# Three buffers of routed rows, an earlier fourth gather, one load per expert and another order of setup in a two-layer attention and mixture-of-experts kernel

## The chip, the cores and the metric

The kernel runs on one NeuronCore of a Trainium2 chip. Its engines are TensorE (PE), VectorE (DVE), ScalarE (ACT), GpSimd (POOL) and SyncE (SP), and 16 DMA engines move data for them. The metric is the device time of one execution in microseconds (us); several runs are timed and the median counts. Beside them stands one execution taken with the hardware profiler, and all rows in this text are from it.

## What is computed

The reference holds 8 batches of 256 tokens of width 128 and adds four sublayers to them, each on the layer-normalised rows:

```python
x = x + xattn0(layernorm(x), ctx)                    # 16 heads of 8, 64 keys per batch
x = x + moe0(layernorm(x))   # 16 experts 128->256->128, relu, top 2, no capacity
x = x + xattn1(layernorm(x), ctx, ctx, masks)        # the same size, masked
x = x + moe1(layernorm(x))   # 8 experts 128->512->128, gelu, top 2, capacity 256
```

In `moe0` each token's two experts are weighted by a softmax over their two logits. In `moe1` a token counts for an expert only if it is among the first 256 that chose it, all first choices before all second ones.

## The kernel before

The order of each engine's instructions is written out by hand; engines wait for each other by named semaphores. There are four stages.

**Setup (to about 26 us).** SP (`block.sync`) and ACT (`block.scalar`) issue the loads. Keys and queries are split in three bfloat16 parts each (high, middle, low), and six pieces of 16 partitions, three high, two middle and one low, are laid under each other by SBUF-to-SBUF DMAs: `k_rows(0)` of SP fills `krep`, from which DVE makes the stacked keys `kst` (`keys(0)` for the batches 0 to 3, `keys(1)` for the others). For batch 0 ACT issues the six pieces of `qst` itself (`q_part`), for every later batch SP does (`q_rows`). ACT also makes `keep`, eight copies of a mask. DVE takes the row maxima (`maximum`), which PE transposes and ACT copies to `rm` (`maxima`) ahead of the transposed scores.

**Attention of either layer.** `steps` runs an order of stages over iterations `i`. In iteration `i` PE does the transposed scores and values of batch `i`, the scores of batch `i+1` and the queries of `i+2`; DVE normalises the rows to be routed (`rows_out`) of batch `i-1` and finds expert and rank (`slots`) of batch `i-2`. SP runs `q_rows(i+2)`, so the six pieces of `qst` stand between the query product of a batch and its scores.

**Experts of layer 0.** `send_first` on POOL scatters each batch's rows to DRAM with four indirect DMAs. Then 62 blocks of 128 rows (31 for each half of the batches, step `s` of a loop on PE, DVE and ACT) are loaded, multiplied and stored to `ys0`; PE's two products per block are `hidden` and `result`, and the hidden values are in `h0`. POOL's `gather(b)` brings a batch's result rows back to `yl[b % 4]`, which lies in the tensor `hT`; `h0` lies in the place of buffer 3, so

```python
if b == 3:
    pool.wait_ge(sem.by_ok, NB0)        # the last block is done
```

stands ahead of the fourth gather. Batches 0 to 2 are scaled and added to `x` within the blocks by DVE (`add_rows`, four multiply-adds). Batches 3 to 7 are scaled by ACT (`scale_rows`) and added by DVE (`add_scaled`). Batch 3's `scale_rows` stands between the last block and `maxima(1, 0)` on ACT; batch 4's stands in iteration 0 of layer 1, between the first and second `weights`. Gathers 4 to 7 also wait for the last store of `ys0` (semaphores `back`).

**Routing and experts of layer 1.** `send_second(b)` on POOL waits for `rows_out(1, b)` (semaphore `xl_ok`), copies the rows a second time and adds their numbers, waits for `slots(1, b)` and scatters with four indirect DMAs. The rows `xl` have two buffers, so `rows_out(b)` first waits until the scatter of batch `b-2` has landed (semaphores `sent`). When all scatters have landed, SP loads each of the 8 experts' windows of 256 rows in two DMAs, PE does the experts (`expert_x`, `expert_h`, `expert_y`), POOL scatters the results, and they are loaded, weighted, added and stored.

Of the kernel before, what the change touches and what calls it, by code (L numbers as in the profile page):

```python
# [13 lines left out]
P = 128  # L14
# [32 lines left out]
SKIP = 1 << 20  # L47

# [5 lines left out]
def tensors(nc, ctx):  # L54
# [80 lines left out]
    m.xl = sb("xl", [P, 2, 2, QT, ROW])  # L135
# [43 lines left out]
    m.h0 = m.hT[:, 1, 2 * F0:4 * F0].rearrange("p (n f) -> p n f", n=2)  # L179
# [10 lines left out]
def mixture_kernel(nc, a, out):  # L190
    with ExitStack() as ctx:
# [7 lines left out]
        sem.in_q = ctx.enter_context(nc.semaphore("in_q"))  # L199
        sem.in_l1 = ctx.enter_context(nc.semaphore("in_l1"))  # L200
# [107 lines left out]
        sent = [sems("sent_a", 2), sems("sent_b", 2)]  # L308
# [48 lines left out]
        def _(sp):  # L357
# [65 lines left out]
            for dst, src in ((m.iota_e[:], a["c_iota"]), (m.ids[:], a["c_ids"]), (m.padrow[:], a["c_pad"]),  # L423
                             (m.number[:], a["c_number"])):
                sp.dma_start(dst, src).then_inc(sem.in_place, 16)
# [66 lines left out]
            for done in sent[1]:  # L492
                sp.wait_ge(done, 16 * NT)
# [18 lines left out]
        def _(pe):  # L512
# [84 lines left out]
            def scores(L, b, u):  # L597

                n, t, g = B * L + b, u // 2, u % 2
                if u == 0:  # L600
# [3 lines left out]
                    pe.wait_ge(qst_in[n % 3], 16 * NP * (n // 3 + 1))  # L604
# [90 lines left out]
            def xl_transpose(L, b):  # L695
# [6 lines left out]
                for t in range(QT):  # L702
                    i = pe.transpose(PM[:, t * P:(t + 1) * P], m.xl[:, n % 2, 0, t, 0:D], m.ident[:])
# [200 lines left out]
        def _(dve):  # L904
# [1068 lines left out]
```

## Time and profile before

| | us |
|---|---|
| median of 3 timed runs | 378.68 (377.49 to 379.99) |
| the profiled execution, its own time | 375.6 |
| its span, first to last instruction | 373.7 |
| PE busy | 266.4 (71%) |
| DVE busy | 225.5 (60%) |
| ACT busy | 190.7 (51%) |
| POOL busy | 146.3 (39%) |
| mean granted TensorE clock | 0.877 of full |

All times on the axis are us from the first instruction. In a timeline row the first number is the start, the second the time from the first to the last of the merged instructions, then engine, line, operation, output and inputs; the bracket gives the idle time of the engine before it and what ended it. A chain row gives start, length and what the end of the program hung on there. SPq and ACTq are DMA issues of these engines. The clock is a share of full speed.

### The profile page before, as it was taken

What the parts mean: (1) busy time and instruction counts of PE and PEld (TensorE: products, weight loads), DVE (VectorE), ACT (ScalarE), POOL (GpSimd) and SP (SyncE); (2) the same over time, 40 slices, a digit from 0 to 9 for tenths busy, and PEclk for the clock granted to TensorE, in tenths of its full rate; (3) what the DMA queues carried; (4) which work ended last, traced back from release to release, by engine and by line L of the source; (5) the groups of instructions that cost most, each with busy time, mean ns of one, the idle gap of its engine ahead of it and who ended that gap; (6) DMA issues with size and microseconds to landing.
All of it is one profiled execution on the core that took longest, in us unless ns stands there. A gap on an engine that the chain in (4) does not pass through costs nothing.

```text
span 373.7 us, 7620 instructions
## 1 busy us (share of the span) xinstructions
PE 266.4 (71%) x2117; PEld 200.9 (54%) x2133; DVE 225.5 (60%) x896; ACT 190.7 (51%) x529; POOL 146.3 (39%) x175
## 2 busy tenths in 40 slices
PE   7367879888769889789899387888867303999200
PEld 3235546555438787668787165566645202899100
DVE  7649668888875676668666368999864440011161
ACT  3345746665435755456787257776644011555050
POOL 6014004444437403407600677054444570245460
PEclk9865989999978999999999979999997555999755
DMA  6794775575923435725643327444470013211291
GB/s 134 90 152 138 200 232 170 157 206 163 291 79 86 114 87 122 154 66 140 157 116 100 92 70 212 106 129 134 128 205 30 29 42 74 63 37 35 65 264 42
DMA packets 70600, 45.91 MB, mean 123 GB/s; under 512 B 8656, under 2 KB 67024, under 8 KB 70560
## 3 DMA queue, kind: packets, MB, share of 16 engines
q1 hardware_dynamic: 65408, 37.22, 38.4%
q0 software_dynamic: 3584, 7.36, 6.9%
q10 hardware_dynamic: 1568, 0.86, 1.4%
q8 instruction: 18, 0.29, 0.4%
q14 instruction: 22, 0.18, 0.2%
HBM read 21.92 MB, written 15.62 MB: 100 GB/s over the span
## 4 chain that ended last, share of the span: by engine, by line
PE 38%; DVE 20%; DMA 13%; issue 10%; SPq 5%; POOL 5%; ACT 4%; ACTq 1%; DVEq 1%; POOLq 0%
PE ps L802 8%; PE ps L811 7%; DMA qst<-ql 5%; SPq L419 5%; DVE mx L1006 4%; PE ps L878 4%; POOL xs L1824 3%; PE ps L887 3%; DMA xs<-xl,slot 3%; DVE xl L1209 2%; PE ps L792 2%; PE ps L595 2%; PE ps L614 2%; DVE x L1014 1%; DMA pi<-in_mask_Bx1x1xS_ik 1%
## 5 line engine op out<-in xcount | busy, mean ns | idle before, releaser
L1810 POOL DMA_INDIRECT xs<-xl,slot x32 | 31.5, 984 | 75.9 <-DVE slot L1171 68.6
L1728 ACT ACTIVATE hT<-ps,b 128x128 f32<-128x128 f32 x124 | 39.0, 364 | 23.7 <-PE ps L802 22.8
L1837 POOL DMA_INDIRECT hT<-ys,yrow x32 | 33.6, 1049 | 39.8 <-DVE yb L1457 21.8
L1641 ACT ACTIVATE pT<-ps 128x512 f32<-128x512 f32 x64 | 37.8, 592 | 20.7 <-PE ps L653 20.0
L1006 DVE TENSOR_REDUCE mx<-ps 128x8 bf16<-128x512 f32 x64 | 43.2, 684 | 7.5 <-PE ps L614 7.1
L1824 POOL DMA_INDIRECT xs<-xl,slot x32 | 31.8, 992 | 38.8 <-DVE slot L1171 27.7
L802 PE MATMUL ps<-xbT,w1b 128*128 128x128 f32 x248 | 39.9, 284 | 7.1 <-ACT xbT L1580 4.2
L811 PE MATMUL ps<-w,hT 128*128 x248 | 40.1, 284 | 1.3 <-ACT hT L1728 0.3
L802 PEld LDWEIGHTS ps<-xbT,w1b 128*128 128x128 f32 x248 | 32.7, 192 | 12.2 <-ACT xbT L1580 7.1
L653 PE MATMUL ps<-qst,kst 128*128 128x256 bf16 x128 | 35.4, 299 | 0.0
L811 PEld LDWEIGHTS ps<-w,hT 128*128 128x128 f32 x248 | 32.5, 191 | 4.6 <-issue 4.3
L1457 DVE TENSOR_TENSOR yb<-ps,b 128x128 f32<-128x128 f32 x62 | 18.1, 291 | 24.8 <-PE ps L811 22.1
L614 PE MATMUL ps<-kst,qst 128*128 128x128 bf16 x256 | 25.6, 233 | 8.2 <-DMA qst<-ql 5.4
L1580 ACT ACTIVATE xbT<-ps 128x128 f32<-128x128 f32 (+1 forms) x70 | 20.1, 288 | 18.4 <-PE ps L870 10.0
L1567 DVE TENSOR_TENSOR yb<-ps,b 128x128 f32<-128x128 f32 x16 | 3.9, 286 | 39.4 <-PE ps L887 39.4
L614 PEld LDWEIGHTS ps<-kst,qst 128*128 128x128 bf16 x256 | 19.9, 105 | 14.3 <-issue 7.4
L1911 POOL DMA_INDIRECT ys<-yb,xb x16 | 15.7, 979 | 26.7 <-DVE yb L1567 23.9
L1784 ACT ACTIVATE hT<-ps,b 128x256 f32<-128x256 f32 x32 | 14.3, 474 | 13.4 <-PE ps L878 13.4
L652 PE MATMUL ps<-mb,sel 128*128 128x256 bf16 x64 | 17.6, 298 | 4.8 <-ACT mb L1580 4.8
L1449 DVE COPY w1b<-w 128x256 f32 x62 | 18.6, 301 | 4.0 <-PE ps L802 1.6
L667 PE MATMUL ps<-pT,vb 128*32 128x256 f32 x256 | 18.0, 400 | 1.3 <-ACT pT L1641 1.2
L652 PE MATMUL ps<-rm,sel 128*128 128x256 bf16 x64 | 17.5, 297 | 1.1 <-DVE vb L962 1.1
(241 smaller groups left out, 617.6 us busy)
## 6 DMA issues: line engine op xcount, KB each, us to landing
w<-in_L_ffn_W SPq DMA_DIRECT2D x24, 256.0 KB
xb<-xs SPq DMA_DIRECT2D x62, 64.0 KB, 2.0
ys<-yb SPq DMA_DIRECT2D x14, 256.0 KB
qst<-qh SPq DMA_DIRECT2D x45, 64.0 KB, 2.5
xs<-hT SPq DMA_DIRECT2D x4, 512.0 KB, 5.3
w<-in_L_ffn_W SPq DMA_DIRECT2D x16, 128.0 KB
ys<-hT SPq DMA_DIRECT2D x4, 512.0 KB
w<-ys SPq DMA_DIRECT2D x8, 256.0 KB, 5.0
```

The lines of the kernel that those rows point to most:

```text
L614: i = mm(o[:, c * P:(c + 1) * P], m.qst[:, n % 3, 4 * g + c, t * P:(t + 1) * P], m.kst[:, b, 4 * g + c, :, :], start=(L == 0), stop=True, ...
L652: mm(o, m.sel[:, 2 * u + c, :], m.mb[:, b, :] if L else m.rm[:, n % 2, :], start=(c == 0), stop=False, skip_group_check=True)
L653: i = mm(o, m.kst[:, b, 2 * u + c, :, :], m.qst[:, n % 3, 2 * u + c, :], start=False, stop=True, skip_group_check=True)
L802: i = mm(to_bank(J)[:, g * P:(g + 1) * P], m.w1b[:, J % 2, g * P:(g + 1) * P], m.xbT[:, J % 2, 0:P])
L811: i = mm(to_bank(J)[:, F0:F0 + D], m.h0[:, J % 2, g * P:(g + 1) * P], m.w2_0[:, g, bass.ds(e * D, D)], start=(g == 0), stop=(g == 1))
L1006: dve.tensor_reduce(m.mx[:, n % 2, u // 2, 8 * (u % 2):8 * (u % 2) + 8], PA[u % 2][:].rearrange("p (h k) -> p h k", h=8), AX.X, ALU.max).t ...
L1580: return fn(o, i, ACT.Copy)
L1641: fn(m.pT[:, 2 * u:2 * u + 2, :].rearrange("p c q -> p (c q)"), PT_[u % 2][:], ACT.Exp, scale=SCALE).then_inc(sem.pT_ok, 1)
L1728: i = fn(m.h0[:, J % 2, g * P:(g + 1) * P], [PT_[0], PT_[1], PO][J % 3][:, g * P:(g + 1) * P], ACT.Relu, bias=m.b1_0[:, bass.ds(e, 1), g])
L1810: pool.indirect_dma_start(xs0[b // SPLIT], bass.IndirectOffsetOnAxis(ap=m.slot[:, 2 * b + t, k:k + 1], axis=0), m.xl[:, b % 2, 0, t, 0:D], ...
L1824: pool.indirect_dma_start(xs1, bass.IndirectOffsetOnAxis(ap=m.slot[:, 2 * b + t, k:k + 1], axis=0), xl[:, k, t, :], None, bounds_check=E1N ...
L1837: pool.indirect_dma_start(m.yl[:, b % 4, k, t, :], None, ys0[b // SPLIT], bass.IndirectOffsetOnAxis(ap=m.yrow[:, 2 * b + t, k:k + 1], axis=0),
```

## The change

- `xl` gets three buffers (`XLB = 3`), and `sent` three semaphores per layer; `scattered(b, j)` counts the DMAs of the batches below `b` that used buffer `j`.
- On POOL the second copy of the rows is a function of its own, and batch `b+1` is copied ahead of the scatter of batch `b`.
- `h0` moves from `hT` to `oT[:, 0]`, the wait of the fourth gather for the last block is gone, and batch 3 is added within the blocks by `add_rows` at the steps 59 and 60, its moments at 62 and 63. ACT's `scale_rows` of batch 3 is gone.
- The window of an expert of layer 1 is one DMA of 128x2x129 instead of two of 128x129.
- PE runs 16 matmuls of 512 columns on ones after `last_counts`.
- SP issues the second load of `x`, five small loads and the four constants of `in_place` ahead of `k_rows(0)`.
- The three high pieces of `qst` of batch 0 are issued by POOL (a semaphore of their own, `first_q`) instead of ACT, and ACT issues the low piece ahead of `normal(0, 1)`.
- DVE takes the moments, the root and the shift of batch 2 around `keys(0)`, ACT normalises batch 2 ahead of `keep`.

```diff
-    m.xl = sb("xl", [P, 2, 2, QT, ROW])
+    m.xl = sb("xl", [P, XLB, 2, QT, ROW])
...
-    m.h0 = m.hT[:, 1, 2 * F0:4 * F0].rearrange("p (n f) -> p n f", n=2)
+    m.h0 = m.oT[:, 0]
...
+        def scattered(b, j):
+
+            return 64 * len(range(j, b, XLB))
+
+        def q_landed(eng, n):
+
+            if n == 0:
+                eng.wait_ge(sem.first_q, 16 * 3)
+            eng.wait_ge(qst_in[n % 3], 16 * NP * (n // 3 + 1) - (0 if n % 3 else 16 * 3))
...
-            k_rows(0)
             load_x(1)
...
+            for dst, src in ((m.iota_e[:], a["c_iota"]), (m.ids[:], a["c_ids"]), (m.padrow[:], a["c_pad"]),
+                             (m.number[:], a["c_number"])):
+                sp.dma_start(dst, src).then_inc(sem.in_place, 16)
+            k_rows(0)
...
-                for h in range(2):
-                    sp.dma_start(m.xb[:, 2 * e + h, :], xs1[bass.ds(row[e] + h * P, P), :]).then_inc(window_in[e], 16)
+                sp.dma_start(m.xb[:, 2 * e:2 * e + 2, :], xs1[bass.ds(row[e], CAP), :].rearrange("(h p) d -> p h d", p=P)).then_inc(window_in[e], 16)
...
             last_counts()
+            warm_up(PA[0], 16)
...
             def rows_out(L, b):
                 n, p = B * L + b, b % 2
-                if b >= 2:
-                    dve.wait_ge(sent[L][b % 2], 64 * (b // 2))
+                if b >= XLB:
+                    dve.wait_ge(sent[L][b % XLB], scattered(b, b % XLB))
...
-            add_scaled(3, 0)
-            add_scaled(3, 1)
-            fresh_moments(1, 3)
-            fresh_mean(1, 3)
...
-            scale_rows(1, 3, 0)
-            scale_rows(1, 3, 1)
             maxima(1, 0)
...
-                if b == 3:
-                    pool.wait_ge(sem.by_ok, NB0)
                 wait(pool, sem.mbc_ok, b - 3)
...
             q_high(0, 0)
-            q_part(0)
             q_middle(0, 0)
             q_part(1)
+            q_part(2)
             normal(0, 1)
-            q_part(2)
+            guess(0, -1)
             xnT(0, 1)
             q_high(0, 1)
             q_middle(0, 1)
+            normal(0, 2)
             act.wait_ge(sem.sub_ok, 1)
...
             maxima(0, 0)
-            guess(0, -1)
-            normal(0, 2)
...
             pool.wait_ge(sem.zero_ok, 1)
+            pool.wait_ge(sem.qh_ok, 1)
+            for i in (0, 1, 2):
+                pool.dma_start(m.qst[16 * i:16 * i + 16, 0, :, :], m.qh[:, 0, :]).then_inc(sem.first_q, 16)
...
+            second_copy(0)
             for b in range(B):
+                if b + 1 < B:
+                    second_copy(b + 1)
                 send_second(b)
```

DVE in the setup, before. `kst` is `keys`, `qr` and `ql` the middle and low rests of batch 1's query, `mx` the four maxima of batch 0, `st` and `mv` the moments of batch 2, `vb` the value rows, `u`, `t`, `rs` and `shift` the root of batch 2:

```order
L931 TENSOR_SCALAR kst<-krep,hmask 96x32x64 x2
L1145 TENSOR_TENSOR qr<-ps,qh 128x256
L1152 TENSOR_TENSOR ql<-qr,qm 128x256
L1006 TENSOR_REDUCE mx<-ps 128x8 x4
L1019 BN_STATS st<-x 128x6 x2
L1024 BN_AGGR mv<-st 128x2 x2
L962 COPY vb<-ps 64x32x8 x4
L1197 SCALAR_TENSOR_TENSOR u<-g 128x2
L1198 SCALAR_TENSOR_TENSOR t<-mv,u 128x2
L1199 SCALAR_TENSOR_TENSOR rs<-t,g 128x2
L1215 SCALAR_TENSOR_TENSOR shift<-mv,rs 128x2
L931 TENSOR_SCALAR kst<-krep,hmask 96x32x64 x2
```

The same place of DVE now:

```order
L1031 BN_STATS st<-x 128x6 x2
L1036 BN_AGGR mv<-st 128x2 x2
L943 TENSOR_SCALAR kst<-krep,hmask 96x32x64 x2
L1209 SCALAR_TENSOR_TENSOR u<-g 128x2
L1210 SCALAR_TENSOR_TENSOR t<-mv,u 128x2
L1211 SCALAR_TENSOR_TENSOR rs<-t,g 128x2
L1227 SCALAR_TENSOR_TENSOR shift<-mv,rs 128x2
L1157 TENSOR_TENSOR qr<-ps,qh 128x256
L1164 TENSOR_TENSOR ql<-qr,qm 128x256
L1018 TENSOR_REDUCE mx<-ps 128x8 x4
L974 COPY vb<-ps 64x32x8 x4
L943 TENSOR_SCALAR kst<-krep,hmask 96x32x64 x2
```

The moments of batch 2 moved ahead of the first `keys`, its root from behind the value rows to ahead of batch 1's rests.

DVE at the end of layer 0's experts, before, from the result of the last block but one. `yb` is a block's result, `mx` the maxima of layer 1's batch 0 (the last row is iteration 0), `x<-x,hT` is `add_scaled(3)`:

```order
L1457 TENSOR_TENSOR yb<-ps,b_0 128x128
L1457 ISA
L1457 TENSOR_TENSOR yb<-ps,b_0 128x128
L1006 TENSOR_REDUCE mx<-ps 128x8 x4
L1050 TENSOR_TENSOR x<-x,hT 128x256 x2
L1019 BN_STATS st<-x 128x6 x2
L1024 BN_AGGR mv<-st 128x2 x2
L1006 TENSOR_REDUCE mx<-ps 128x8
```

The same place now:

```order
L1469 TENSOR_TENSOR yb<-ps,b_0 128x128
L1031 BN_STATS st<-x 128x6 x2
L1469 ISA
L1469 TENSOR_TENSOR yb<-ps,b_0 128x128
L1036 BN_AGGR mv<-st 128x2 x2
L1018 TENSOR_REDUCE mx<-ps 128x8 x5
```

The addition of batch 3 left this place (as four multiply-adds it stands six and four rows of DVE further up), and the maxima of the two batches follow each other.

POOL from the last gathers of layer 0 to the first scatters of layer 1, before:

```order
L1837 DMA hT<-ys,yrow 128x128 x32
L1817 COPY xl<-xl 128x2x128
L1818 COPY xl<-ids 128x4
L1824 DMA xs<-xl,slot 32768x129 x4
L1817 COPY xl<-xl 128x2x128
L1818 COPY xl<-ids 128x4
L1824 DMA xs<-xl,slot 32768x129 x4
```

And now:

```order
L1849 DMA hT<-ys,yrow 128x128 x32
L1828 COPY xl<-xl 128x2x128
L1829 COPY xl<-ids 128x4
L1828 COPY xl<-xl 128x2x128
L1829 COPY xl<-ids 128x4
L1838 DMA xs<-xl,slot 32768x129 x4
L1828 COPY xl<-xl 128x2x128
L1829 COPY xl<-ids 128x4
L1838 DMA xs<-xl,slot 32768x129 x4
```

The copies of a batch moved one scatter ahead; behind the last copies two scatters follow each other.

## Rows read from the trace of the kernel before

**Rows 1.** Timeline of DVE in the setup.
```profile
21.20 1.41 DVE L931 TENSOR_SCALAR kst<-krep,hmask 96x2048 bf16<-96x2048 bf16 x2 [3.97 <-DMA krep<-kl]
...
26.05 2.68 DVE L1006 TENSOR_REDUCE mx<-ps 128x8 bf16<-128x512 f32 x4 [2.21 <-PE ps L614]
...
29.33 1.72 DVE L962 COPY vb<-ps 64x256 f32<-64x256 f32 x4
...
31.74 1.41 DVE L931 TENSOR_SCALAR kst<-krep,hmask 96x2048 bf16<-96x2048 bf16 x2
```
**Rows 2.** The chain that ended last, in the setup.
```profile
17.10 8.40 DMA qst<-ql
```
**Rows 3.** Timelines of POOL, SP and ACT from layer 0's last block on.
```profile
206.73 0.99 POOL L1837 DMA_INDIRECT hT<-ys,yrow  x1 [21.81 <-DVE yb L1457]
...
212.01 0.99 POOL L1837 DMA_INDIRECT hT<-ys,yrow  x1 [0.38 <-issue]
...
208.59 0.59 SPq L462 DMA_DIRECT2D ys<-yb  x1
...
213.23 1.28 ACT L1607 ACTIVATE hT<-hT,wt 128x128 f32<-128x128 f32 x4 [7.40 <-DMA hT<-ys,yrow]
...
218.74 0.69 ACT L1607 ACTIVATE hT<-hT,wt 128x128 f32<-128x128 f32 x2 [1.05 <-DMA hT<-ys,yrow]
...
220.50 0.42 ACT L1580 ACTIVATE qh<-qf 128x256 bf16<-128x256 f32 x1 [0.58 <-DVE qf L1140]
```
**Rows 4.** Timeline of DVE at the end of layer 1's routing.
```profile
279.74 0.60 DVE L1209 TENSOR_SCALAR xl<-x,mv,rs 128x128 f32<-128x128 f32 x2 [1.98 <-DMA xs<-xl,slot]
...
287.76 0.61 DVE L1209 TENSOR_SCALAR xl<-x,mv,rs 128x128 f32<-128x128 f32 x2 [1.28 <-DMA xs<-xl,slot]
...
296.03 0.60 DVE L1209 TENSOR_SCALAR xl<-x,mv,rs 128x128 f32<-128x128 f32 x2 [2.40 <-DMA xs<-xl,slot]
...
301.24 0.16 DVE L1171 SCALAR_TENSOR_TENSOR slot<-i,rk 128x4 uint32<-128x4 uint32 x1
```
**Rows 5.** Timeline of POOL there: copy of batch 7, its first and last scatter.
```profile
302.94 0.42 POOL L1817 COPY xl<-xl 128x256 f32<-128x256 f32 x1
...
304.28 0.99 POOL L1824 DMA_INDIRECT xs<-xl,slot  x1 [0.80 <-POOL xl L1818]
...
308.14 0.98 POOL L1824 DMA_INDIRECT xs<-xl,slot  x1 [0.30 <-issue]
```
**Rows 6.** The chain in layer 1's experts: a window load, the products, the last ones.
```profile
311.80 1.90 DMA xb<-xs
...
314.97 3.79 PE ps L878 x8
...
323.65 1.73 PE ps L878 x8
...
344.05 1.80 PE ps L887 x16
```
**Rows 7.** DMA queues from 11 to 26 us: packets, MB, share of 16 engines.
```profile
q1 hardware_dynamic: 2826, 1.53, 83.6%
q10 hardware_dynamic: 864, 0.39, 22.3%
```
**Rows 8.** Timeline of ACT in the setup.
```profile
23.30 3.28 ACT L1709 ACTIVATE keep<-subT,pf 64x256 bf16<-64x256 f32 x8
...
31.86 0.88 ACT L1598 ACTIVATE xn<-x,shift,rs 128x128 f32<-128x128 f32 x2 [1.72 <-DVE shift L1215]
...
35.22 0.38 ACT L1580 ACTIVATE qh<-ps 128x256 bf16<-128x256 f32 x1 [0.26 <-PE ps L595]
```
**Rows 9.** Stretches: busy us (count) of PE, PEld, DVE, ACT, POOL; clock, DMA share, GB/s.
```profile
180.00:200.00 20.00, 18.50 (x143) 16.71 (x143) 13.23 (x60) 15.46 (x57) 3.98 (x4) 1.00 0.49 130
350.00:351.00 1.00, 0.00 (x0) 0.00 (x0) 0.00 (x0) 0.00 (x0) 0.69 (x2) 0.57 0.19 66
```
**Rows 10.** Timeline of PE in the setup: eight matmuls of 512 columns.
```profile
20.15 3.04 PE L518 MATMUL ps<-onesb 128*128 128x512 bf16 x8
```

More of the change, by code:

```diff
@@ L47 @@
 SKIP = 1 << 20
+XLB = 3
 class Named:
@@ L422, in _ @@
             load_x(2)
-            for dst, src in ((m.iota_e[:], a["c_iota"]), (m.ids[:], a["c_ids"]), (m.padrow[:], a["c_pad"]),
-                             (m.number[:], a["c_number"])):
-                sp.dma_start(dst, src).then_inc(sem.in_place, 16)
             clear(0)
@@ L449, in load_block @@
                     sp.wait_ge(sem.table_ok, h + 1)
-                    for done in sent[0]:
-                        sp.wait_ge(done, 64 * (HALVES[h][1] // 2))
+                    for r, done in enumerate(sent[0]):
+                        sp.wait_ge(done, scattered(HALVES[h][1], r))
                 if j % 8 == 0:
@@ L491, in _ @@
             sp.wait_ge(sem.table_ok, 3)
-            for done in sent[1]:
-                sp.wait_ge(done, 16 * NT)
+            for j, done in enumerate(sent[1]):
+                sp.wait_ge(done, scattered(B, j))
             row = eight(mybir.EngineType.SP, m.blk_r[0:1, 2, 0:E1N], E1N * REG1 - CAP)
             for e in range(E1N):
-                for h in range(2):
-                    sp.dma_start(m.xb[:, 2 * e + h, :], xs1[bass.ds(row[e] + h * P, P), :]).then_inc(window_in[e], 16)
+                sp.dma_start(m.xb[:, 2 * e:2 * e + 2, :], xs1[bass.ds(row[e], CAP), :].rearrange("(h p) d -> p h d", p=P)).then_inc(window_in[e], 16)
             for done in back[1]:
@@ L1045, in add_scaled @@
                 if k == 0:
-                    dve.wait_ge(sem.rows_in, 2 * (b - 2))
+                    dve.wait_ge(sem.rows_in, 2 * (b - 3))
                 else:
@@ L1426, in _ @@
             copy(m.sel[0:80].rearrange("p c k -> p (c k)"), m.self32[:]).then_inc(sem.sel_ok, 1)
+            fresh_moments(0, 2)
+            fresh_mean(0, 2)
             keys(0)
+            newton(0, -1)
+            shifts(0, 2)
             rest_query(0, 1)
@@ L1550, in _ @@
                     low_query(1, (s - 55) // 6)
+                if s in (59, 60):
+                    add_rows(3, s - 59)
+                if s == 62:
+                    fresh_moments(1, 3)
+                if s == 63:
+                    fresh_mean(1, 3)
             for u in range(4):
                 maximum(1, 0, u)
-            add_scaled(3, 0)
-            add_scaled(3, 1)
-            fresh_moments(1, 3)
-            fresh_mean(1, 3)
             steps(1, [(second_iteration, None)], first=0)
@@ L1684, in q_part @@
             def q_part(part):
-                act.wait_ge([sem.qh_ok, sem.qm_ok, sem.ql_ok][part], 1)
+                act.wait_ge([None, sem.qm_ok, sem.ql_ok][part], 1)
                 for i in [i for i, p in enumerate(Q_PART) if p == part]:
@@ L1810, in send_first, with second_copy @@
                         pool.indirect_dma_start(xs0[b // SPLIT], bass.IndirectOffsetOnAxis(ap=m.slot[:, 2 * b + t, k:k + 1], axis=0),
-                                                m.xl[:, b % 2, 0, t, 0:D], None, bounds_check=last_slot,
-                                                oob_is_err=False).then_inc(sent[0][b % 2], 16)
-            def send_second(b):
-                xl = m.xl[:, b % 2]
+                                                m.xl[:, b % XLB, 0, t, 0:D], None, bounds_check=last_slot,
+                                                oob_is_err=False).then_inc(sent[0][b % XLB], 16)
+            def second_copy(b):
+                xl = m.xl[:, b % XLB]
                 pool.wait_ge(sem.xl_ok, B + b + 1)
@@ L1819, in send_second @@
                                  m.ids[:, 2 * b:2 * b + 2, :].rearrange("p t k -> p k t")).then_inc(sem.g_step, 1)
+            def send_second(b):
+                xl = m.xl[:, b % XLB]
                 pool.wait_ge(sem.g_step, b + 1)
```

23 lines of the change are left out of this document (10 added, 13 removed).

## The prediction

> **What bounds the kernel now.** I read four views in this order: the timeline of the setup beside the chain of waits, the timelines around the end of layer 0's experts, those of DVE and POOL at the end of layer 1's routing, and stretches with the granted clock. No engine bounds the whole. There are four waits that the change touches.
>
> In the setup DVE gets the keys at 21.20 and then stands from the rests of batch 1 until 26.05, because the scores of batch 0 need `qst` [rows 1]. The chain of waits has the low piece of `qst` under way for 8.40 us, to 25.50 [rows 2].
>
> After layer 0's last block ACT sits idle for 7.40 us, until the fourth gather has landed, scales batch 3 for 1.28 us and only then copies the maxima that PE waits for. That gather starts at 206.73, after 21.81 us of idle POOL, behind the last block [rows 3].
>
> At the end of layer 1's routing DVE waits three times, for 1.98, 1.28 and 2.40 us, before it writes the rows of batches 5, 6 and 7, each time for the scatter of two batches earlier [rows 4]. POOL scatters batch 7 from 304.28 on, its last DMA at 308.14 [rows 5], and nothing else runs until the windows can be loaded.
>
> Layer 1's experts begin at the lower clock: their first eight products take 3.79 us, later ones 1.73 [rows 6].
>
> **Setup.** The moved loads are 408 KB that stood on SP's queue between `krep` and the end of `qst` (the second quarter of `x` 256, `bp` and `wp` 64 each, three of 8). Between 11 and 26 us the two queues took 83.6% and 22.3% of 15 us of all engines for 1.92 MB together, 8.3 us per MB [rows 7]. The moved bytes are thus worth 3.4 us (my estimate from these rows), and `qst` lands at about 25.5 - 3.4 = 22.1. They go out before `krep`'s first part is ready and delay nothing that I can see. `krep` I leave at 21.20, because what came before it on SP's queue is the same.
>
> DVE from there, at its own durations: `kst` 1.41, to 22.6; the root of batch 2, now ahead of the rests, 0.7 (from 29.33 + 1.72 to 31.74), to 23.3; the rest, ACT's middle part and the low part, some 0.43 each (ACT's copies of this size take 0.38 and 0.42 [rows 3, 8]), to 24.65. The maxima start there instead of at 26.05 (scores need `qst` 22.1 and `kst` 22.6: both there), take 2.68, the value rows 1.72, and the second `kst` starts at 29.05 instead of 31.74: 2.7 earlier [rows 1]. ACT normalises batch 2 (0.88) from 24.2 and makes `keep` (3.28) until 28.4, so its copy of the maxima, now behind them, ends at 28.8, and PE comes to the transposition of batch 2 behind three groups of scores, at about 30.5; in the kernel before it waited for it until 32.74. That is 2.2 [rows 8]. From there to `qh` at 35.22 everything follows. I take 2.4. What is late next is the chain of batch 2's query, through six issues of SP, as before. The shift is carried on: in attention of layer 0 DVE and PE take turns without slack, and its DMAs move with them.
>
> Here stands a rule to weigh. In the rows ACT's queue got 22.3% beside 83.6% [rows 7], so equal turns are not what they show; they fit an order by time of issue. The Trainium skill, page "DMA: Bandwidth & Descriptors", section "Queues, rings and completion order", has each DMA engine take turns between its queues, packet by packet. By it the pieces on three queues would push `krep` back. Outside of that rule the bound is this: `krep` could be behind all of `qst`'s 3.35 us (22.3% of 15) instead of about half of it, 1.7 later, and the setup gives 0.7. The other bound is 4.5, if with fewer bytes around it `krep` lands 2 us earlier.
>
> **End of layer 0's experts.** Gather 3 now follows gather 2, long before. ACT's wait of 7.40 and the scaling of 1.28 go. Most of this is given back at once: batch 4's scaling stands two stages further on ACT, ahead of the second `weights` and of `q_high`. It ran at 218.74, when gather 4 had landed, and gather 4 waits for the last store, issued at 208.59 for 0.59 us [rows 3]. In the kernel before gather 4 started at 212.01, right behind gather 3; the store had landed at some time between 209.2 and 212.0. With 210.9, near the middle, gather 4 and all behind it are 1.1 earlier. `q_high` came 1.76 after that scaling's start; now PE's product is long done and 0.69 + 0.6 remain, some 0.4 less at best. I take 1.2, bounds 0.3 and 2.8 (store landed at 209.2). Queued behind ACT's wait are the exponentials of batch 0, and PE waits for those.
>
> The four multiply-adds of batch 3 at steps 59 and 60 are hidden: DVE is busy for 13.23 of 20 us there, PE for 18.50 [rows 9]. ACT needed 1.28 for such four, so without that cover they cost at most 1.3. `h0` in another tensor costs nothing; sizes and waits are the same.
>
> **End of layer 1's routing.** With three buffers rows 5 wait for scatter 2, rows 6 for 3, rows 7 for 4. Those have landed. Relative to a loop that is otherwise unchanged: rows 5 start at 279.74 - 1.98 = 277.76, end 278.4. POOL's turn is a copy of 0.54 (302.94 to 304.28 - 0.80), a gap of 0.80, then 3.86 from the first to the last DMA and 0.98 for that [rows 5], 6.2 in all. Scatter 4 starts at 279.75 and ends at 284.6. Rows 6 came 6.74 after the start of rows 5 (286.48 without the wait), so they start at 277.76 + 6.74 = 284.5 and end at 285.1; copy and scatter 5: 286.45 to 291.3. Rows 7 came 5.87 after rows 6: 290.4, not late. Scatter 6 from 292.6 to 297.5, scatter 7 from 297.8 with no copy in between; batch 7's slots, 5.37 after its rows [rows 4], are there at 295.8. The last DMA starts at 301.65 instead of 308.14, 6.5 earlier, or 7.0 if rows 6 come while POOL is still scattering. I take 6.7. Now POOL bounds, not DVE; the coupling that is added, each scatter behind the copy of the next batch, delays scatters 0 to 3 by some 0.3 us each, and no one waits for these.
>
> **Windows.** The first expert waited for a second issue; one issue of SP takes 0.59 [rows 3], and a load twice as large may land up to 0.4 later. I take 0.4, bounds 0 and 0.6. Later experts are not late in either form.
>
> **Matmuls on ones.** Eight such took 3.04 us [rows 10], so sixteen take about 6.1, from 295.8 to 301.9. The first window is there at 313.7 - 6.7 - 0.4 = 306.6. PE would be idle for 4.7 us between. At the end of the program PE stopped at 345.85 [rows 6] and the granted clock was still full for a part of 350 to 351 (mean 0.57, so to about 350.1) [rows 9], 4.3 us later. The gap here is a little longer; I count 0, bounds 0 and 2.1 (3.79 less 1.73).
>
> **Sum.** 2.4 + 1.2 + 6.7 + 0.4 = 10.7 us. From the profiled execution's own 375.6 that is 364.9. That execution lies 3.1 under the median 378.68, so the forecast is 368.0 as a median.
>
> **Rivals.** *The clock is kept into layer 1's experts.* The gap is only 0.4 us beyond what the rows show as survived; against it, batch 7's slots may come earlier and lengthen it. It gives 2.1 more: 365.9.
>
> *The setup gives nothing or loses.* The high pieces of `qst` go through POOL, whose DMAs in this trace are all indirect ones of 1 us and 0.3 between, which would be 4 us and landed by 20; no row shows a plain one. If each took three times as long, they would land 3 us behind 22.6 and eat the 2.4: 370 to 371. The Trainium skill, page "SBUF — State Buffer", section "SBUF: two separate sides", says that a DMA of GpSimd's queue starves while VectorE runs a copy within SBUF in a two-port mode. By it the four casts of the constants come into question, just when POOL issues; no row here prices it.
>
> *The routing gives half.* If PE runs at its lower clock there, rows and slots of the batches 6 and 7 stay late, the slack of 1.5 us of the slots goes, and 3.5 instead of 6.7 is left: 371.2. For it: DVE's waits are few and short (5.66 us), and against it that rows 6 and 7 are reached by steps measured at the lower clock already.
>
> *The last store is early*, and nearly all of ACT's wait goes, 4 instead of 1.2: 365. Against it: gather 4 needs 4 DMAs and its landing after any store.
>
> *The change does not do what it says*: moving `h0` frees buffer 3 in name only, if gather 3 is still held by something else. POOL was idle for 21.81 us before it and only the last block ended that. I give it under 0.01, within the first number below.
>
> *Slower.* One mechanism could do it: the granted clock falls in layer 0's experts. It was full there, with PE busy 18.50 of 20 us [rows 9]; at the lower level the same products took 3.79 instead of 1.73 [rows 6], so 20 us of blocks become some 37. One such stretch costs 17: 378.7 - 10.7 + 17 = 385. It decides from about 13 us of such work. It would need a pause of PE at the start of the blocks, for instance for the last window rows; the change adds no such wait and takes some away.
>
> **How the numbers follow.** Forecast as worked out 0.50, clock kept 0.16, setup nothing 0.15, routing half 0.10, store early 0.05, slower 0.04. Faster by over 1% means under 374.9, which all but the last reach; 1% is about what a measurement of this kernel can tell from no change. I leave 0.08 for two losses together and for what no case names: faster 0.88, within 1% 0.08, slower 0.04. The range takes in the clock and the early store below (with the better setup, 363) and the two weaker cases above, with a half of each other's loss: 363.0 to 373.0.
>
> **What would show it.** Right: the chain no longer has 8 us of `qst`; the second `kst` starts near 29; ACT's wait after the last block is shorter but one for gather 4 stays; DVE has no wait for `xs`; scatters 5, 6 and 7 follow each other on POOL at some 6 us. Wrong: `kst` later than 22, a `q_high` of batch 2 less than 0.5 us or more than 2.8 us ahead of the setup's shift, or gaps over 1 us between the last three scatters.

## The result, and the profile after

The changed kernel takes 367.43 us as the median of four runs (366.19 to 370.36), the kernel before 378.85 beside it (377.49 to 379.99): a ratio of 0.9711, 95% interval 0.9645 to 0.9777. The profiled execution of the changed kernel is its longest (370.36, span 368.5) and that of before is shorter than all its timed ones (375.6), so the two profiles show 5.2 of the 11.4 us. They are therefore compared below between landmarks inside them.

**Setup.** Timeline of DVE, to be held against [rows 1]:

```profile
22.05 1.41 DVE L943 TENSOR_SCALAR kst<-krep,hmask 96x2048 bf16<-96x2048 bf16 x2 [5.19 <-DMA krep<-kl]
...
25.28 2.48 DVE L1018 TENSOR_REDUCE mx<-ps 128x8 bf16<-128x512 f32 x4
...
29.44 1.41 DVE L943 TENSOR_SCALAR kst<-krep,hmask 96x2048 bf16<-96x2048 bf16 x2
```

The keys come 0.85 us later than before. But the maxima no longer wait for the scores behind `qst`, and the second `kst` starts 2.3 us earlier.

**End of layer 0's experts.** Timeline of ACT, against [rows 3, 8]; DVE has the last block's result at 207.52 here and had it at 206.16 before:

```profile
33.37 0.38 ACT L1594 ACTIVATE qh<-ps 128x256 bf16<-128x256 f32 x1 [0.26 <-PE ps L606]
...
211.57 0.37 ACT L1594 ACTIVATE mb<-ps 16x256 bf16<-16x256 bf16 x1 [4.39 <-PE ps L649]
212.65 0.60 ACT L1655 ACTIVATE pT<-ps 128x512 f32<-128x512 f32 x1 [0.70 <-PE ps L664]
...
218.57 0.69 ACT L1621 ACTIVATE hT<-hT,wt 128x128 f32<-128x128 f32 x2 [4.86 <-DMA hT<-ys,yrow]
219.17 0.57 ACT L1655 ACTIVATE pT<-ps 128x512 f32<-128x512 f32 x1
219.64 0.40 ACT L1594 ACTIVATE qh<-qf 128x256 bf16<-128x256 f32 x1
...
230.65 0.42 ACT L1594 ACTIVATE qh<-qf 128x256 bf16<-128x256 f32 x1 [0.57 <-DVE qf L1152]
```

ACT's 7.40 us of waiting are gone, and 4.86 have grown in front of batch 4's scaling. Counted from the last block, `qh` of batch 2 comes after 12.12 us instead of 14.34 (220.50 - 206.16): 2.2 gained. The next `qh` comes 11.0 us later, where it took 9.1 before. PE's timeline shows where. It is given in the changed kernel, also for what follows:

```profile
219.79 0.39 PE L663 MATMUL ps<-mb,sel 128*128 128x256 bf16 x1 [3.63 <-ACT pT L1655]
...
296.13 5.72 PE L529 MATMUL ps<-onesb 128*128 128x512 bf16 x16
307.23 0.65 PE L882 MATMUL ps<-ident,xb 128*128 128x128 f32 x2 [5.38 <-DMA xb<-xs]
308.35 3.78 PE L890 MATMUL ps<-xbT,w 128*128 128x256 f32 x8 [0.47 <-ACT xbT L1594]
```

Stretches of the changed kernel (columns as in [rows 9]; the clock is the third number from the end):

```profile
8.00:11.00 3.00, 2.99 (x21) 2.21 (x20) 2.79 (x15) 2.65 (x9) 0.00 (x0) 1.00 0.34 69
...
220.00:222.00 2.00, 1.68 (x9) 0.95 (x7) 1.64 (x4) 1.96 (x7) 1.70 (x2) 0.50 0.38 98
226.00:228.00 2.00, 2.00 (x13) 1.41 (x12) 1.21 (x3) 0.65 (x2) 1.39 (x3) 0.50 1.03 322
304.00:306.00 2.00, 0.00 (x0) 0.00 (x0) 0.00 (x0) 0.00 (x0) 0.00 (x0) 1.00 0.04 6
306.00:308.00 2.00, 0.65 (x2) 0.28 (x2) 0.00 (x0) 0.09 (x1) 0.00 (x0) 0.81 0.86 211
```

And the kernel before in its own iteration 0:

```profile
212.00:214.00 2.00, 0.00 (x0) 0.00 (x0) 0.00 (x0) 0.77 (x3) 1.69 (x2) 0.90 0.23 59
214.00:216.00 2.00, 1.04 (x5) 0.73 (x6) 1.36 (x5) 0.88 (x3) 1.53 (x2) 0.50 0.15 39
...
220.00:222.00 2.00, 1.95 (x15) 1.41 (x15) 1.99 (x4) 1.25 (x4) 1.66 (x2) 0.89 0.25 64
222.00:224.00 2.00, 1.12 (x17) 0.78 (x19) 1.64 (x6) 1.68 (x7) 1.39 (x3) 1.00 0.52 130
```

Its PE had a pause too, but earlier:

```profile
214.96 0.39 PE L652 MATMUL ps<-mb,sel 128*128 128x256 bf16 x1 [4.77 <-ACT mb L1580]
```

So the pause and the half clock were not added by the change; they moved. In the changed kernel PE had done its first work of layer 1 by 216, paused for 3.63 us, and then worked until about 228.7 at 0.50; the clock was at half for 10.2 us, from 218.5 on. Before, the pause of 4.77 us ended at 214.96, and the clock was at half for 6.8 us, from 213.6 to 220.4. That was over when `qh` of batch 2 came (220.50), where now most of it lies behind that copy.

**Routing of layer 1.** POOL's timeline, against [rows 5]: first DMA of the scatters 3 to 7, and the last of all:

```profile
271.77 0.99 POOL L1838 DMA_INDIRECT xs<-xl,slot  x1 [0.75 <-POOL xl L1829]
...
280.38 0.99 POOL L1838 DMA_INDIRECT xs<-xl,slot  x1 [0.75 <-POOL xl L1829]
...
286.29 0.99 POOL L1838 DMA_INDIRECT xs<-xl,slot  x1 [0.44 <-issue]
...
292.59 0.98 POOL L1838 DMA_INDIRECT xs<-xl,slot  x1 [0.74 <-POOL xl L1829]
...
297.73 0.98 POOL L1838 DMA_INDIRECT xs<-xl,slot  x1 [0.30 <-issue]
...
301.59 0.98 POOL L1838 DMA_INDIRECT xs<-xl,slot  x1 [0.30 <-issue]
```

Scatters 4 to 7 follow each other at 5.9, 6.3 and 5.1 us, and DVE has no wait for `xs` left. In the kernel before scatter 3 started at 270.98 and scatter 7 at 304.28 [rows 5]: 33.30 us against 25.96 now.

**Matmuls on ones.** The window is there 5.38 us after the sixteen end. The clock is still full at 306 and falls at about 307.2 (0.62 of the last stretch at full), just as the experts begin: the first eight products take 3.78, as before [rows 6].

### The profile page after: what moved, and what is told of

Same layout as the page of the kernel before. It is cut to its first block, busy times and chain, and to the rows that moved or that the text cites. A ratio compares the mean times of both kernels' runs of the same rounds, so it can differ in the third digit from the quotient of the medians.

```text
span 368.5 us, 7646 instructions
## 1 busy us (share of the span) xinstructions
PE 276.1 (75%) x2149; PEld 203.1 (55%) x2149; DVE 227.0 (62%) x898; ACT 188.3 (51%) x525; POOL 147.6 (40%) x178
## 4 chain that ended last, share of the span: by engine, by line
PE 42%; DVE 24%; DMA 10%; issue 9%; ACT 5%; POOL 3%; SPq 3%; DVEq 1%; ACTq 0%; POOLq 0%
PE ps L813 8%; PE ps L822 7%; DVE mx L1018 5%; PE ps L890 5%; PE ps L899 3%; PE ps L678 2%; DMA krep<-kl 2%; SPq L434 2%; PE ps L803 2%; PE ps L686 2%; PE ps L663 2%; DVE xl L1221 2%; PE ps L625 2%; DVE x L1026 2%; PE ps L664 1%
## 5 line engine op out<-in xcount | busy, mean ns | idle before, releaser
L1741 ACT ACTIVATE oT<-ps,b 128x128 f32<-128x128 f32 x124 | 38.7, 363 | 25.0 <-PE ps L813 24.5
L1849 POOL DMA_INDIRECT hT<-ys,yrow x32 | 32.2, 1005 | 41.7 <-issue 31.3
L813 PE MATMUL ps<-xbT,w1b 128*128 128x128 f32 x248 | 40.7, 287 | 7.8 <-ACT xbT L1594 4.3
L822 PE MATMUL ps<-w,oT 128*128 x248 | 40.7, 287 | 0.9 <-ACT oT L1741 0.2
L822 PEld LDWEIGHTS ps<-w,oT 128*128 128x128 f32 x248 | 33.0, 193 | 4.0 <-issue 3.5
L664 PE MATMUL ps<-qst,kst 128*128 128x256 bf16 x128 | 33.6, 288 | 0.0
L1581 DVE TENSOR_TENSOR yb<-ps,b 128x128 f32<-128x128 f32 x16 | 3.9, 286 | 38.9 <-PE ps L899 38.9
L625 PEld LDWEIGHTS ps<-kst,qst 128*128 128x128 bf16 x256 | 19.6, 103 | 14.2 <-issue 4.4
L1461 DVE COPY w1b<-w 128x256 f32 x62 | 19.5, 314 | 4.0 <-issue 2.2
L1795 ACT ACTIVATE hT<-ps,b 128x256 f32<-128x256 f32 x32 | 14.3, 473 | 13.9 <-PE ps L890 13.9
L678 PE MATMUL ps<-pT,vb 128*32 128x256 f32 x256 | 18.9, 415 | 1.4 <-ACT pT L1655 1.3
L663 PE MATMUL ps<-mb,sel 128*128 128x256 bf16 x64 | 16.5, 284 | 4.3 <-ACT pT L1655 3.9
L890 PE MATMUL ps<-xbT,w 128*128 128x256 f32 x64 | 17.6, 424 | 0.9 <-ACT xbT L1594 0.9
```

Source lines behind the costliest of these rows:

```text
L625: i = mm(o[:, c * P:(c + 1) * P], m.qst[:, n % 3, 4 * g + c, t * P:(t + 1) * P], m.kst[:, b, 4 * g + c, :, :], start=(L == 0), stop=True, ...
L664: i = mm(o, m.kst[:, b, 2 * u + c, :, :], m.qst[:, n % 3, 2 * u + c, :], start=False, stop=True, skip_group_check=True)
L678: i = mm(PO[r:r + 32, (c // 4) * S:(c // 4 + 1) * S], vb[L][:, b, c, :], m.pT[:, c, :])
L813: i = mm(to_bank(J)[:, g * P:(g + 1) * P], m.w1b[:, J % 2, g * P:(g + 1) * P], m.xbT[:, J % 2, 0:P])
L822: i = mm(to_bank(J)[:, F0:F0 + D], m.h0[:, J % 2, g * P:(g + 1) * P], m.w2_0[:, g, bass.ds(e * D, D)], start=(g == 0), stop=(g == 1))
L890: mm(m.ps[g][:, 0:S], m.w1_1[:, e, g * P:(g + 1) * P], m.xbT[:, e % 2, :]).then_inc(sem.eh_ps, 1)
```

## The experiments

The median of the kernel before on the chips of the four groups of runs was 378.11 (e0 to e3), 378.44 (e4 to e7), 377.0 (e8 to e10) and 377.03 (e11).

**e0: the changed kernel again.**

> The changed kernel once more, beside the kernels with one part undone, so that these are compared on the same chip. The profiled execution was 2.9 us above its median and lost about 1.5 us of blocks in a stretch of 4 us at half the granted clock (157 to 161) and more in iteration 0 of layer 1. Theory: that is not part of the change, and the stretch at 157 is absent in a fast execution; the median is 367.4 again, within 2. Rival: the dip comes with the change; then every profile of it shows the dip.

368.56 us (367.74 to 368.75), ratio 0.9731 (0.967 to 0.9792). The clock was at half from 157.1 to 160.5 in the first profile of the changed kernel. In e0 it was not, so this dip belongs to an execution. (e2, e5, e6 and e7 have such a dip of 3.4 us between 151 and 160; the one profile of the kernel before has none.) The pause and the half clock in iteration 0 are there again, 3.57 us and 10.2 us, and these belong to the kernel.

**e1: two buffers.** `-XLB = 3` `+XLB = 2`

> The changed kernel with XLB = 2, all else kept, the copy of the next batch ahead of the scatter too. Theory (the third buffer is what the tail gained): DVE waits for the scatter of two batches earlier again before rows 5, 6 and 7, the last scatter starts 6 to 7 us later, and the time is 6.7 us above the changed kernel, about 374. Rival (the copy ahead of the scatter carries a part): 3 us or less are lost.

375.18 us: 6.6 more than e0. DVE waits again for the scatter of two batches earlier (timeline of e1):

```profile
280.20 0.74 DVE L1221 TENSOR_SCALAR xl<-x,mv,rs 128x128 f32<-128x128 f32 x2 [3.05 <-DMA xs<-xl,slot]
...
288.83 0.60 DVE L1221 TENSOR_SCALAR xl<-x,mv,rs 128x128 f32<-128x128 f32 x2 [1.26 <-DMA xs<-xl,slot]
...
297.18 0.60 DVE L1221 TENSOR_SCALAR xl<-x,mv,rs 128x128 f32<-128x128 f32 x2 [2.99 <-DMA xs<-xl,slot]
```

From scatter 3 (270.55) to scatter 7 (304.28) it takes 33.73 us, in e0 25.65. The copy ahead of the scatter alone gives nothing. Not all of the loss need be DVE's waits: in e1 PE's clock was also at half from 279.9 to 286.8, in e0 only from 289.8 on, which may itself follow from the waits.

**e2: the setup as it was.** SP's loads, the high pieces on ACT, DVE's and ACT's order; in short:

```diff
+            k_rows(0)
             load_x(1)
...
-            k_rows(0)
...
             maxima(0, 0)
+            guess(0, -1)
+            normal(0, 2)
```

> The changed kernel with the whole order of the setup as it was: SP's loads, the high pieces on ACT, the root and the normalisation of batch 2 late. Theory: qh of batch 2 comes 1.9 us later as in the two profiles (33.37 against 35.22), and about 1.2 of it reach the end, since the distance between the two kernels was 1.2 at the second scatter of layer 0: about 368.7. The forecast's term, 2.4, would give 369.8. Rival (the setup gives nothing at the end): within 0.5 us of the changed kernel.

369.68 us (367.84 to 371.03): 1.1 more than e0, by ranges that overlap. In the profile `qh` of batch 2 is at 35.12, 1.9 later than in e0 (33.24). The first scatter of layer 0 is at 58.89, against 58.43 in e0, 58.73 in the first profile and 59.89 before: of 1.9 us between 0.2 and 1.5 are left there, the larger figure being the one against the kernel before. The moved loads and the new order of DVE and ACT were not undone apart, so how they share the 1.9 us is open.

**e3: the end of layer 0's experts as it was.**

```diff
+                if b == 3:
+                    pool.wait_ge(sem.by_ok, NB0)
...
+            scale_rows(1, 3, 0)
+            scale_rows(1, 3, 1)
             maxima(1, 0)
```

> The changed kernel with the end of layer 0's experts as it was: h0 in buffer 3, the fourth gather behind the last block, batch 3 scaled by ACT and added after the blocks. Theory: the middle part of the queries of layer 1's batch 2 comes 1.2 to 2.2 us later after the last block (1.2 is the forecast's term, 2.2 the difference of the two profiles), and the time is that much longer. Rival: the profile lost in iteration 0, where PE ran 8.6 us at half the clock after a pause of 3.6 us that the kernel before did not have; then undoing this costs nothing or gains up to 1 us.

369.74 us (368.24 to 370.69), 1.2 more than e0, again by ranges that overlap. The rows say more, since they leave out what lies ahead of the last block. From its result to the first scatter of layer 1:

| kernel | from, to | us |
|---|---|---|
| before | 206.16, 244.30 | 38.1 |
| e3 | 205.06, 243.69 | 38.6 |
| changed kernel | 207.52, 245.38 | 37.9 |
| e0, e1, e2, e5, e6, e7, e8 (same order here) | | 38.4, 39.0, 37.9, 38.0, 37.9, 37.4, 38.9 |
| e9 (e3 with ACT's scaling later) | 202.21, 241.43 | 39.2 |
| e4, e10, e11 (ACT's scaling later) | | 35.8, 36.9, 36.0 |

The eight with the change have a mean of 38.2 and lie between 37.4 and 39.0: it gave nothing here that these rows can tell. What is gained at the queries of batch 2 (12.1 in e0, 14.3 in e3) is nearly gone by the next ones (23.7 and 23.9). The clock may have a share in that. Between these two landmarks it was at half for 6.8 us in the kernel before and in e3, and for 10.2 us in the changed kernel, e0, e1, e2, e5, e6 and e8. The only profile with the change and with 6.8 us is e7, and it has the shortest way of the eight, 37.4; that is one profile. The expectation of e3 says that the kernel before did not have PE's pause; it had one of 4.77 us (above), and e3 has one of 4.71.

**e4: ACT scales behind the four weights.**

```diff
-(weights, 0, 0), (xnT, 2), (scale_rows, 4, 0), (weights, 0, 1),
+(weights, 0, 0), (xnT, 2), (weights, 0, 1),
...
-(weights, 0, 3), (scale_rows, 4, 1), (maxima, 1),
+(weights, 0, 3), (scale_rows, 4, 0), (scale_rows, 4, 1), (maxima, 1),
```

> The changed kernel, but in layer 1's attention ACT scales the rows of batch i+4 behind the four weights and the queries' parts of iteration i, not between the first and second weights. Theory (the gain of the earlier gathers is 2.2 us at the queries of batch 2 and is given back in iteration 0, because ACT waits 4.8 us for gather 4 in front of the second weights, PE pauses 3.6 us and then works 8 to 9 us at half the clock): ACT no longer waits there, PE keeps the full clock, q_high of batch 2 comes at about 215 instead of 217.8, that of batch 3 at about 224 to 226 instead of 229.4, and the time is 3 to 4 us less, about 365. Rival (the iteration is bound by the landing of the six pieces or by the addition of batch 4): less than 1 us.

364.13 us (362.6 to 365.0), ratio 0.9627 (0.9582 to 0.9672). Timeline of ACT in e4, whose last block is at 203.44:

```profile
208.58 0.60 ACT L1655 ACTIVATE pT<-ps 128x512 f32<-128x512 f32 x1 [0.70 <-PE ps L664]
209.68 0.60 ACT L1655 ACTIVATE pT<-ps 128x512 f32<-128x512 f32 x1
...
211.13 0.42 ACT L1594 ACTIVATE qh<-qf 128x256 bf16<-128x256 f32 x1 [0.85 <-DVE qf L1152]
...
215.65 1.28 ACT L1621 ACTIVATE hT<-hT,wt 128x128 f32<-128x128 f32 x4 [2.27 <-DMA hT<-ys,yrow]
...
223.33 0.42 ACT L1594 ACTIVATE qh<-qf 128x256 bf16<-128x256 f32 x1 [1.66 <-DVE qf L1152]
```

`qh` comes 7.7 us after the last block instead of 12.1. Gather 4 is waited for behind the weights, and of the 4.4 us 1.3 to 2.4 are left at the first scatter (table): PE now pauses later, for 2.96 us up to 218. Against the expectation the clock was not kept: it fell at 219.2, but it was back at 222.6, after 3.4 us where e0 had 10.2. (In e10 and e11, with the same order, it was at half for 6.8 us.) The 4.4 us of the medians are more than the rows bear out; the profiled execution also had an early start (below).

**e5: 32 matmuls on ones; e6: none.** `-warm_up(PA[0], 16)` `+warm_up(PA[0], 32)`; in e6 the line is gone.

> The changed kernel with 32 matmuls on ones instead of 16. Theory (the 16 end 4.5 to 5.4 us before the first window and the clock falls just as the experts begin): 16 more take 3.4 us at the full clock and end under 1 us before the window, the first eight products take 1.73 instead of 3.75, and the time is 2 us less, about 366.5. Rival (the clock falls at that time whatever PE did): the first products take 3.7 again and the time is the same or up to 0.5 longer, where the matmuls hold up the first transpositions.

> The changed kernel without the 16 matmuls on ones. Theory (they end too early to matter): the first eight products take 3.75 as with them, the time is within 0.5 us, about 368.5. Rival (they help in part, by an earlier rise of the clock within the first expert): the second eight products take longer than 2 us, and the time is 0.5 to 1 us more. In the kernel before, without them, the second eight took 1.99.

e5: 363.52 us (360.41 to 367.11). e6: 368.77 (364.6 to 369.89). Timelines of PE, e5 and then e6:

```profile
300.86 0.41 PE L882 MATMUL ps<-ident,xb 128*128 128x128 f32 x2 [1.68 <-DMA xb<-xs]
301.75 1.99 PE L890 MATMUL ps<-xbT,w 128*128 128x256 f32 x8 [0.47 <-ACT xbT L1594]
```

```profile
306.81 0.66 PE L881 MATMUL ps<-ident,xb 128*128 128x128 f32 x2 [11.00 <-DMA xb<-xs]
307.94 3.78 PE L889 MATMUL ps<-xbT,w 128*128 128x256 f32 x8 [0.47 <-ACT xbT L1593]
312.62 2.51 PE L889 MATMUL ps<-xbT,w 128*128 128x256 f32 x8 [0.47 <-ACT xbT L1593]
```

With a pause of 1.68 us the clock stays. From the first DMA of the last scatter to the third expert's first product it is 19.21 us before, 19.63 in the changed kernel, 18.89 in e0, 19.69 in e6, and 17.08, 16.94 and 17.00 in e5, e10 and e11. The other profiles with sixteen (e1 to e4, e7 to e9) have 18.2 to 19.6. Against e6, thirty-two thus give 2.6 to 2.8 us and sixteen 0.1 to 1.5, by where the stretch of half clock falls: in e1, e2 and e4 the first eight products took 3.3 to 3.4 us instead of 3.8. Against the kernel before, thirty-two give 2.1 to 2.3. The rest of e5's lead is not theirs; its profile also has an early start (below).

**e7: the high pieces on ACT's queue.**

```diff
-            for i in (0, 1, 2):
-                pool.dma_start(m.qst[16 * i:16 * i + 16, 0, :, :], m.qh[:, 0, :]).then_inc(sem.first_q, 16)
...
             q_high(0, 0)
+            q_part(0)
```

> The changed kernel with the three high pieces of qst of batch 0 issued by ACT again, ahead of the middle part, and everything else of the new setup kept. Theory (what counts in the setup is the loads moved ahead and the order of DVE; the queue of the high pieces does not matter): ACT's later issues come 1.2 us later (three of 0.4 to 0.6), qst lands no later than krep at 22, and the maxima and the time stay within 0.5 us. Rival (POOL's queue is what the setup gained): qst lands after krep again, the maxima start at 26 as before, and what the setup gives is gone, about 1 us more.

367.07 us (366.67 to 369.93), `kst` at 21.84, the maxima at 25.37, the first scatter at 58.18: the queue of the high pieces does not matter to these (the median lies 1.5 below e0's, by ranges that overlap). On POOL (changed kernel) the three were issued from 13.64 on in 1.82 us, with DVE at the rests of the query and two of its casts. The Trainium skill, page "SBUF — State Buffer", section "SBUF: two separate sides", has such DMAs starve beside VectorE's copies; here nothing of it shows: ACT's issue of the three took 2.18 us in the kernel before. Whether these casts run in the mode that the page means, no row tells.

**e8: the zeros later.** SP stores twice 512 KB of zeros to `xs` for the second half, ahead of iteration 1's pieces; here behind iteration 3's.

```diff
                 if i == 0:
                     load_x(3)
+                if i == 3:
                     clear(1)
```

> The changed kernel, but the two loads of zeros for the second half's rows (xs, 512 KB each) stand on SP behind iteration 3's pieces of qst instead of ahead of iteration 1's. Theory (of the 1.9 us that the setup gains at the query of batch 2 about half is lost because the six pieces of the next iteration are issued behind these loads, 6.35 us for six issues where others take 3.7): the six issues take 3.7 to 4.5 us, the second scatter of layer 0 starts 1 to 2 us earlier than at 68.1 to 68.4, and the time is 1 to 1.5 us less, about 367. Rival (the loads before it, of the weights and of x, fill the DMA engines as well): the issues still take 5 us or more and nothing is gained.

369.65 us (366.38 to 371.1): nothing gained, against the kernel before on its own chip even less than e0 (ratio 0.9813 against 0.9731). SP's timelines of e0 and of e8, and POOL's of e8:

```profile
42.19 4.51 SPq L434 DMA_DIRECT2D qst<-qh  x3
```

```profile
41.34 1.84 SPq L434 DMA_DIRECT2D qst<-qh  x3
```

```profile
64.36 0.99 POOL L1822 DMA_INDIRECT xs<-xl,slot  x1 [4.00 <-DVE slot L1184]
...
74.42 0.99 POOL L1822 DMA_INDIRECT xs<-xl,slot  x1 [4.44 <-DVE slot L1184]
...
88.63 0.99 POOL L1822 DMA_INDIRECT xs<-xl,slot  x1 [8.63 <-DVE slot L1184]
```

Half of the theory holds: without the zeros the six issues take 3.8 us instead of 6.4, and the first scatter starts at 54.66 instead of 58.43, the second at 64.36 instead of 68.13. In iteration 3, beside 512 KB of zeros for `ys`, they cost all of it: the fourth scatter is at 88.63, 88.03 in e0.

**e9: e3 and e4 together.**

> Both: the end of layer 0's experts as it was (h0 in buffer 3, the fourth gather behind the last block), and ACT's scaling behind the four weights. To be read against the same kernel with the early gather (e4, 364.13). Theory (the early gather was worth 2.2 us and only ACT's wait for gather 4 gave it back): 2 to 3 us more than e4, 366 to 367. Rival (the early gather gives nothing at all, the order on ACT does): within 1 us of e4.

369.0 us (365.5 to 371.0), 4.9 more than e4, which ran on another chip; by the table 2.3 to 3.4 more than the three with the early gather. The early gather is worth that once ACT does not wait for gather 4 in front of the weights, and the later scaling without it is worth nothing (39.2 against 38.6 in e3). In the change as made the early gather was worth nothing that the table shows.

**e10: e4 and e5 together. e11: also the zeros spread.**

```diff
-                    clear(1)
+                if i in (2, 4):
+                    clear(1, (4 * i - 8,))
```

> The changed kernel with ACT's scaling behind the four weights and with 32 matmuls on ones. Theory (the two are independent: 2.3 us in iteration 0 of layer 1 and 1.8 to 2.5 us in the first expert): 4 to 5 us under the changed kernel's 368, so 362 to 364, and 4 per cent under the kernel before. Rival (the earlier windows reach into the matmuls on ones, or the clock falls elsewhere): no better than either alone, 364.

> The kernel with ACT's scaling behind the four weights and 32 matmuls on ones, and the two stores of zeros for the second half's rows (512 KB each) spread: one behind the iteration 2's pieces of qst, one behind iteration 4's, the two iterations that have no other store of zeros. Theory (the zeros cost the setup's lead where they stand, and 4 us in iteration 3 where both stand beside the store of zeros to ys; alone they fit): the pieces of iteration 1 are issued in under 4 us as in e8, no distance between two scatters of layer 0 is over 11 us up to the fourth, the third scatter starts 2 to 4 us earlier than the 78.3 of the changed kernel, and the time is 1.5 to 3 us less than e10, 360 to 361.5. Rival (attention is bound by the bytes as a whole, so the lead is lost wherever they stand): within 1 us of e10.

e10: 362.95 us (360.08 to 365.61), ratio 0.961 (0.9567 to 0.9653). e11: 359.90 us (358.63 to 362.65), ratio 0.9547 (0.9508 to 0.9586), the best kernel here. (The profiled execution of e10 is its longest, 365.61.) Its scatters of layer 0 start at 54.91, 64.60, 74.83, 84.77 and 94.75, those of e10 at 57.85, 67.55, 77.52, 87.46 and 97.42: the lead of 2.7 to 3 us holds there, and the medians differ by 3.05, though the ranges overlap.

## Why the prediction was right, and where it was not

The time (0.6 us off), its side and the largest term were right: the tail of the routing carried most. That it is so near is in part luck. The forecast took off 10.7 us; the first runs showed 11.4 and e0 beside its own runs of the kernel before 9.55, and setup and windows gave less than their terms.

**Routing, 6.7.** Right in mechanism and nearly in size: 6.6 by e1's median, 7.3 between the scatters 3 and 7 (8.1 between e1 and e0). Scatters 4 to 7 and the last DMA were put at 279.75, 286.45, 292.6, 297.8 and 301.65 and came at 280.38, 286.29, 292.59, 297.73 and 301.59. Part of that is luck: the loop ran 0.6 to 0.8 later than assumed, and rows 6 came 5.96 us after rows 5 instead of 6.74. PE had the full clock there in the changed kernel (1.00 from 280 to 290), where the kernel before had 0.50 from 282 to 284 and 0.68 from 284 to 286; that this is why they came sooner was not tried alone. The rival "the routing gives half" falls.

**Setup, 2.4.** The step that failed first is "`krep` I leave at 21.20": it landed at 22.05 (21.91 in e0), in this profile by the forecast's own mark ("`kst` later than 22") wrong. DVE's chain behind it ran as worked out, so `qh` gained 1.85. The second that failed is "the shift is carried on": 0.2 to 1.5 of it were left at the first scatter. In iteration 1 the pieces are issued behind the zeros; whoever comes there earlier waits longer (5.25 us of issues before, 6.4 in e0, 3.8 in e8). What the end keeps, 1.1 by the medians, lies midway between the term and the rival "the setup gives nothing", but not by that rival's mechanism: POOL's three issues took 1.82 us in all, and their queue does not matter (e7).

**What `krep` waits for** was not in the forecast as a mechanism, only in its bounds (0.7 to 4.5). In seven of the eleven profiles in which POOL issues the high pieces the clock was full in 8 to 11 us, as above. POOL then began to issue its pieces at 13.45 to 14.11, ahead of the last piece of `krep`, and `kst` started 7.3 to 7.8 us after that piece's issue (changed kernel, e0, e1, e6, e10, e11; 7.2 in e8). In e3, e4, e5 and e9 it was at half. Stretch, POOL and DVE of e5:

```profile
8.00:11.00 3.00, 3.00 (x11) 2.06 (x10) 2.79 (x15) 2.52 (x8) 0.00 (x0) 0.50 0.32 63
```

```profile
14.73 2.34 POOL L1897 DMA_DIRECT2D qst<-qh  x3 [7.76 <-ACT qh L1594]
```

```profile
20.04 1.62 DVE L943 TENSOR_SCALAR kst<-krep,hmask 96x2048 bf16<-96x2048 bf16 x2 [2.94 <-DMA krep<-kl]
```

The query came 1.1 to 1.2 us later (3.0 in e3), its pieces behind all of `krep`'s, and `kst` started 5.7 us after the last issue in all four, at 19.8 to 21.0. The first scatter was at 55.2 to 56.4 instead of 57.9 to 58.7 (without e8 and e11, where the zeros stand elsewhere): the slower start came with the earlier first scatter. This is read across profiles of different kernels, equal up to there, and no run held back the pieces alone, so the cause stays open. It fits the order by time of issue that the forecast took from [rows 7]. The Trainium skill, page "DMA: Bandwidth & Descriptors", section "Queues, rings and completion order", has the engines take turns between queues; by that rule the pieces issued 0.3 to 1.4 us after `krep`'s last one should have held it up too. In these four it does not show; what `krep` would take with nothing behind it, no run has.

**End of layer 0's experts, 1.2.** The local gain was larger than forecast, 2.2 at `qh` of batch 2, and at most 0.3 was left of it by the next `qh` (23.1 us after the last block against 23.4) and at the first scatter (37.9 against 38.1); the other profiles (table under e3) show nothing beyond their spread. The step that failed is the second half of "gather 4 and all behind it are 1.1 earlier". Gather 4 itself was: it started at 212.12, 4.60 us after the last block, against 5.85 before. That is 1.25 earlier, though not as assumed. It started 2.4 us after the end of the store's issue, and by that figure the store of the kernel before landed at about 211.6 (my estimate), not at 210.9; most of the lead came from SP, which issued the low piece of `qst` ahead of the store in 0.60 us instead of 1.82 (and the store in 1.23 instead of 0.59). But "all behind it" did not keep the lead. The forecast named what is queued behind ACT's wait and that PE waits for it, and priced that wait at nothing. The wait gave PE its pause of 3.63 us behind the first transposed scores instead of ahead of them, and then 9 us at half the clock, where the kernel before had 5.5 behind its pause. e4 and e9 together show that the order on ACT kept the early gather's lead from arriving. The clock's share in it was read (e7 in the table), not tried alone.

**Windows, 0.4.** From the last scatter to the first window's transposition: 9.56 us before, 9.50 in the changed kernel, 9.3 to 9.5 in e0 to e7. The term is 0.1 to 0.3; in the profiles the load of 129 KB landed 2.5 us after its issue (median, changed kernel) and the one of 64.5 KB 1.9 (before), so it lands later by what the second issue of 0.6 cost.

**Matmuls on ones, 0.** Right in this profile, and narrowly: the pause was 5.38 us, not 4.7, and the clock fell as the experts began. In others sixteen gave up to 1.5. The rival "the clock is kept" had the right price (2.1, measured 2.1 to 2.8) and needed twice the matmuls.

**Slower.** The clock did dip in the blocks of the first profile, for 3.4 us from 157.1 on; e0 has no such dip, and what it cost was not measured.

The parts undone one by one (1.1 + 1.2 + 6.6) make 8.9 of the 9.55 us between e0 and before on that chip. What the remaining 0.6 is, and why the first four runs showed 11.4 against 9.55, stays open; the spread of the starts is large enough for it. The 1.2 in this sum is e3's median, which the landmarks do not bear out.

## What to carry to other kernels

A wait that is taken away on an engine with a fixed order shows the next one in that order: look at what stands behind it, and move the late operand's work behind everything that does not need it. A lead gained ahead of a stretch with bulk transfers is paid back there unless these move too, to a place with none of their own. Filler work for the clock has to reach close to the real work: here gaps of 1.5 to 1.7 us kept the clock for it, and gaps of 4.4 us and more did not.

## What was not expected of the hardware

The clock outlasts PE's work by no fixed time: full for 5.4 us after the sixteen matmuls in the changed kernel (301.85 to 307.2), but only for 2.4 in e0 (idle from 301.05; the mean of 303 to 304 is 0.73). Programs that are equal up to there start with the full or with half the clock at 8 to 11 us, and here the half was followed by the earlier first scatter. And an issue on SP's queue is not of one price: three issues of `qst` took 1.84 us in e8, without the 1 MB of zeros ahead of them, and 3.0 to 4.5 behind it.
